# A cross attention's outputs with the latent values as weights in two column groups, probabilities normalised before their transposition

**Profiler page.** One profiled execution on the slowest core, in us unless ns is written; L12 is line 12 of the kernel. 1 busy time (PEld: TensorE's weight loads), 2 busy tenths in 40 slices (PEclk: granted clock), 3 DMA queues, 4 the chain that ended last, 5 costly groups with the idle time before them and its releaser, 6 DMA issues.

```text
span 1563.4 us, 41469 instructions
## 1 busy us (share of the span) xinstructions
PE 1411.4 (90%) x16706; PEld 1172.8 (75%) x16706; DVE 966.3 (62%) x3696; ACT 742.5 (47%) x2134; POOL 385.1 (25%) x616
## 2 busy tenths in 40 slices
PE   5688998989999898999989899998989999898946
PEld 3467796868869696886969688796968779695835
DVE  5655757666575766656575765657576665755533
ACT  1254535546453554645354464645445454534421
POOL 2031405032140503223050412305041230503010
PEclk8799999999999999999999999999999999997977
DMA  9400101010010101001010100101010000000000
GB/s 278 160 32 1 33 4 33 2 35 3 5 33 5 32 2 34 3 4 33 4 33 1 35 3 5 33 4 33 1 35 2 11 26 5 3 5 1 2 5 5
DMA packets 29126, 38.44 MB, mean 25 GB/s; under 512 B 12926, under 2 KB 23080, under 8 KB 28936
## 3 DMA queue, kind: packets, MB, share of 16 engines
q1 hardware_dynamic: 28936, 35.80, 7.4%
HBM read 33.69 MB, written 2.10 MB: 23 GB/s over the span
## 4 chain that ended last, share of the span: by engine, by line
PE 65%; DVE 16%; ACT 13%; issue 4%; POOL 1%; DMA 1%; SPq 1%; POOLq 0%; DVEq 0%
PE psx L531 28%; PE psx L748 5%; PE psx L948 5%; PE psx L884 5%; PE psx L816 3%; PE psx L695 3%; PE psx L754 2%; PE psx L742 2%; PE psx L623 2%; ACT LB L1057 2%; ACT LA L988 2%; PE psx L576 2%; DVE LA L1244 1%; PE psx L733 1%; ACT mask L1036 1%
## 5 line engine op out<-in xcount | busy, mean ns | idle before, releaser
L1057 ACT ACTIVATE LB<-LB,stat_b 128x257 f32<-128x257 f32 x256 | 128.5, 504 | 110.1 <-DVE stat_b L1355 109.1
L1355 DVE CUSTOM_DVE_ANT_0 LB<-mask,psx 128x257 f32<-128x257 f32 x256 | 104.8, 420 | 70.1 <-PE psx L748 69.6
L748 PE MATMUL psx<-LB 128*128 128x257 f32 x512 | 140.0, 396 | 1.3 <-DVE XN_b L1372 1.0
L419 POOL TENSOR_TENSOR ve_c<-ve_c,mhalf 128x1 f32<-128x1 f32 x32 | 17.3, 539 | 475.8 <-DVE ve_c L1225 475.8
L531 PE MATMUL psx<-KR,LB 128*128 128x64 f32 x1024 | 130.2, 270 | 0.8 <-DVE XN_b L1372 0.7
L531 PEld LDWEIGHTS psx<-KR,LB 128*128 128x128 f32 x1024 | 124.9, 192 | 2.0 <-issue 0.7
L884 PEld LDWEIGHTS psx<-LC 32*32 32x32 f32 x7680 | 85.1, 109 | 44.9 <-issue 19.7
L884 PE MATMUL psx<-LC 32*32 32x32 f32 x7680 | 103.1, 198 | 10.2 <-DVE LC L1488 3.4
L419 POOL TENSOR_TENSOR ve_a<-ve_a,mhalf 128x1 f32<-128x1 f32 x64 | 35.2, 550 | 264.6 <-DVE ve_a L1225 263.4
L531 PE MATMUL psx<-W1m,XNT_c 128*128 128x176 f32 x512 | 100.1, 318 | 0.0
L531 PE MATMUL psx<-XNT_a,W 128*128 128x128 f32 x768 | 97.9, 278 | 1.6 <-DVE LA L1317 1.1
(11 more groups left out here) (256 smaller groups left out, 3280.6 us busy)
## 6 DMA issues: line engine op xcount, KB each, us to landing
CT<-in_ctxT SPq DMA_DIRECT2D x32, 514.0 KB, 4.5
xin<-in_x SPq DMA_DIRECT2D x16, 128.0 KB, 4.7
LB<-in_W_o SPq DMA_DIRECT2D x1, 2048.0 KB, 11.1
out<-XC SPq DMA_DIRECT2D x16, 128.0 KB, 1.7
W1m<-in_W1T SPq DMA_DIRECT2D x1, 1408.0 KB, 6.4
W2m<-in_W2T SPq DMA_DIRECT2D x1, 1408.0 KB, 10.4
W3m<-in_W3T SPq DMA_DIRECT2D x1, 1408.0 KB, 14.0
segi<-in_itok SPq DMA_DIRECT2D x64, 0.5 KB, 3.8
```

What stands on the lines that cost most here:

```text
L419: pool.tensor_tensor(ve[lane][:, 1:2], ve[lane][:, 0:1], mhalf[:, 0:1], ALU.pow).then_inc(s[f"ln_rstd_{lane}"], 1)
L748: mm(PB[:, q, 0:T], QT[:, b, (2 * pb + q) * P:(2 * pb + q + 1) * P], KT[:, b], start=True, stop=True).then_inc(s["s_ps"], 1)
L1057: act.activation(EX[k % 2][:, q], EX[k % 2][:, q], ACT.Exp, bias=stat["b"][:, m:m + 1], scale=-1.0, accum_out=stat["b"][:, m + 2:m + 3]).t ...
L1355: dve.tensor_tensor_reduce(EX[k % 2][:, q], mask[:, k // 2], PB[:, q, 0:T], -1.0, 3e38, ADD, ALU.min, stat["b"][:, m:m + 1]).then_inc(s["s ...
```

**Old kernel.**

| what | value |
|---|---|
| measured time, median of 3 | 1567.48 us |
| profiled execution, its own time | 1565.23 us |
| its span in the profile | 1563.4 us |
| TensorE matmuls busy | 1411.4 us (90%) |
| TensorE weight loads busy | 1172.8 us (75%) |
| VectorE busy | 966.3 us (62%) |
| ScalarE busy | 742.5 us (47%) |
| GpSimd busy | 385.1 us (25%) |
| chain that ended last | TensorE 65%, VectorE 16%, ScalarE 13% |
| granted TensorE clock, mean | 0.951 |

**Reference program.**

```python
kv_c = kv @ W_kvc                                    # 257 x 64, latent keys and values
scores = (q_nope . k_nope + q_rope . k_rope) * scale # 16 heads x 32 queries x 257 keys
scores = where((k_ids <= seg) & (k_ids >= seg - 8), scores, -1e30)
attn = softmax(scores, axis=-1)
v = (kv_c @ W_uv).reshape(b, lk, H, HD)
out = einsum('bhqk,bkhd->bqhd', attn, v).reshape(b, lq, H * HD) @ W_o
```

**Modification.** The probabilities are multiplied by the reciprocal of their sum before they are transposed. The last key's probabilities are transposed too, by a separate small transposition into two partitions, and copied to SBUF (EL). In the output product, the latent values are now the weights (64 columns, one row pair's half in columns 0 to 63 of the array, the other's in 64 to 127), and the transposed probabilities are streamed; the result appears transposed. The last key is added by a matmul with two contracted rows, whose weights VL hold its latent values block-diagonally. VectorE's work on the outputs and the transposition of the result are gone. The list of turns is rewritten, with a turn n for the multiplication and without oT_last.

```diff
--- before.py
+++ after.py
...
-        ones4 = sb("ones4", [BT, P])
+        ones4 = sb("ones4", [BT, 2])
...
+        VL = sb("VL", [2, BT, 2, KVC])
...
-        VL = view(LB, 1028, BT, KVC)
+        EL = [LB[0:2, 1028 + k * P:1028 + (k + 1) * P] for k in range(2)]
...
-        OC = [XN["b"][:, k * P:(k + 1) * P] for k in range(2)]
...
-                mm(PB[:, 2, P:P + BT * KVC], ones4[:], KLm.rearrange("p a b -> p (a b)"), start=True,
+                mm(PB[0:2, 2, P:P + BT * KVC], ones4[:], KLm.rearrange("p a b -> p (a b)"), start=True,
                    stop=True).then_inc(s["kT_ps"], 1)
...
@@ -749,49 +747,47 @@
                        start=True, stop=True).then_inc(s["s_ps"], 1)
 
                 def probs_T(k, q):
-                    pe.wait_ge(s["e"], nth(t, 2 * k + q, 2 * STEPS))
                     for tc in range(2):
                         last = tr(PB[:, 2, (2 * q + tc) * P:(2 * q + tc + 1) * P], EX[k % 2][:, q, tc * P:(tc + 1) * P], ident)
                     if q == 1:
-                        last.then_inc(s["pT_ps"], 1)
+                        if k + 1 < STEPS:
+                            pe.wait_ge(s["s_max"], nth(t, 2 * k + 2, 2 * STEPS))
+                        tr(PB[0:2, 0, SPARE:SPARE + P], EX[k % 2][:, :, T - 1], ident).then_inc(s["pT_ps"], 1)
 
                 def outputs(k):
+                    pe.wait_ge(s["pT"], nth(t, k, STEPS))
+                    pe.wait_ge(s["left"], nth(t, k, STEPS))
                     if k + 2 < STEPS:
-                        pe.wait_ge(s["s_max"], nth(t, 2 * k + 4, 2 * STEPS))
-                    else:
-                        pe.wait_ge(s["o_sum"], nth(t, k - 1, STEPS))
-                    for q in range(2):
-                        last = chunks(PB[:, 0, SPARE_O + q * KVC:SPARE_O + (q + 1) * KVC], lambda tc: PT[k % 2][:, 2 * q + tc],
-                                      lambda tc: KR[u][:, 2 * (k // 2) + tc, 0:KVC], 2)
-                    last.then_inc(s["o_ps"], 1)
-
-                def output_T(k):
-                    pe.wait_ge(s["oc"], nth(t, k, STEPS))
-                    if k + 3 < STEPS:
-                        pe.wait_ge(s["s_max"], nth(t, 2 * k + 7, 2 * STEPS))
-                    elif k + 1 < STEPS:
+                        pe.wait_ge(s["s_max"], nth(t, 2 * k + 5, 2 * STEPS))
+                    elif k > 0:
                         pe.wait_ge(s["oT"], nth(t, k - 1, STEPS))
-                    tr(PB[:, 1 if k < STEPS - 1 else 2, SPARE:SPARE + P], OC[k % 2], ident).then_inc(s["oT_ps"], 1)
+                    for tc in range(2):
+                        for q in range(2):
+                            mm(PB[q * KVC:(q + 1) * KVC, 1, SPARE:SPARE + P], KR[u][:, 2 * (k // 2) + tc, 0:KVC],
+                               PT[k % 2][:, 2 * q + tc], start=tc == 0, stop=False, tile_position=(0, q * KVC))
+                    mm(PB[:, 1, SPARE:SPARE + P], VL[:, k // 2].rearrange("p q n -> p (q n)"), EL[k % 2],
+                       start=False, stop=True).then_inc(s["o_ps"], 1)
 
                 for k in range(-1, STEPS):
                     if k + 1 < STEPS:
                         yield f"b.s{k + 1}"
                         if k < 0:
                             pe.wait_ge(s["qT"], nth(t, 1, 4))
-                        elif k < 2:
+                        elif k < 1:
                             pe.wait_ge(s["s_max"], nth(t, 2 * k, 2 * STEPS))
                         else:
-                            pe.wait_ge(s["o_sum"], nth(t, k - 2, STEPS))
+                            pe.wait_ge(s["left"], nth(t, k - 1, STEPS))
                         scores(k + 1, 0)
                         if k < 0:
                             pe.wait_ge(s["qT"], nth(t, 3, 4))
-                        elif k < 3:
+                        elif k < 2:
                             pe.wait_ge(s["s_max"], nth(t, 2 * k + 1, 2 * STEPS))
                         else:
-                            pe.wait_ge(s["oT"], nth(t, k - 3, STEPS))
+                            pe.wait_ge(s["oT"], nth(t, k - 2, STEPS))
                         scores(k + 1, 1)
                     if k >= 0:
                         yield f"b.p{k}"
+                        pe.wait_ge(s["probs"], nth(t, k, STEPS))
                         if k > 0:
                             pe.wait_ge(s["pT"], nth(t, k - 1, STEPS))
                         probs_T(k, 0)
@@ -800,14 +796,8 @@
                     if k > 0:
                         yield f"b.o{k - 1}"
                         outputs(k - 1)
-                        if k > 1:
-                            output_T(k - 2)
                 yield f"b.o{STEPS - 1}"
-                pe.wait_ge(s["pT"], nth(t, STEPS - 1, STEPS))
                 outputs(STEPS - 1)
-                output_T(STEPS - 2)
-                yield "b.oT_last"
-                output_T(STEPS - 1)
                 for hp in range(XH // 2):
                     if hp % 4 == 0:
                         yield f"b.up{hp // 4}"
@@ -1027,7 +1017,10 @@
                 yield "b.kleftT"
                 act.wait_ge(s["kT_ps"], nth(t, 2, 3))
                 act.copy(KT[:, :, T - 1:T], PB[:, 2, 0:BT].unsqueeze(2))
-                act.copy(VL.rearrange("p b n -> p (b n)"), PB[:, 2, P:P + BT * KVC]).then_inc(s["kT"], 1)
+                for q in range(2):
+                    last = act.activation(VL[:, :, q], PB[0:2, 2, P:P + BT * KVC].rearrange("p (b n) -> p b n", b=BT), ACT.Copy,
+                                          scale=ident[0:2, q:q + 1])
+                last.then_inc(s["kT"], 1)
                 yield "b.mask"
                 act.wait_ge(s["segf"], nth(t))
                 if t > 0:
@@ -1058,10 +1051,10 @@
                                    accum_out=stat["b"][:, m + 2:m + 3]).then_inc(s["e"], 1)
 
                 def output_T(k):
-                    act.wait_ge(s["oT_ps"], nth(t, k, STEPS))
+                    act.wait_ge(s["o_ps"], nth(t, k, STEPS))
                     b, pb = divmod(k, 2)
                     act.copy(OT[:, 4 * pb:4 * pb + 4, b * S:(b + 1) * S],
-                             PB[:, 1 if k < STEPS - 1 else 2, SPARE:SPARE + P].rearrange("p (j s) -> p j s", s=S)).then_inc(s["oT"], 1)
+                             PB[:, 1, SPARE:SPARE + P].rearrange("p (j s) -> p j s", s=S)).then_inc(s["oT"], 1)
 
                 for k in range(-1, STEPS):
                     if k + 1 < STEPS:
@@ -1074,12 +1067,10 @@
                         if k > 1:
                             act.wait_ge(s["o_ps"], nth(t, k - 2, STEPS))
                         act.copy(PT[k % 2].rearrange("p a n -> p (a n)"), PB[:, 2]).then_inc(s["pT"], 1)
-                    if k > 1:
+                    if k > 0:
                         yield f"b.o{k - 1}"
-                        output_T(k - 2)
+                        output_T(k - 1)
                 yield f"b.o{STEPS - 1}"
-                output_T(STEPS - 2)
-                yield "b.oT_last"
                 output_T(STEPS - 1)
 
             def lane_c(t):
@@ -1351,33 +1342,25 @@
                     if k == 0 and q == 0:
                         dve.wait_ge(s["maskb"], nth(t))
                     if k > 1 and q == 0:
-                        dve.wait_ge(s["o_left"], nth(t, k - 2, STEPS))
+                        dve.wait_ge(s["pT_ps"], nth(t, k - 2, STEPS))
                     dve.tensor_tensor_reduce(EX[k % 2][:, q], mask[:, k // 2], PB[:, q, 0:T], -1.0, 3e38, ADD, ALU.min,
                                              stat["b"][:, m:m + 1]).then_inc(s["s_max"], 1)
 
-                def sums(k):
+                def normalize(k):
                     m = 4 * (k % 2)
                     dve.wait_ge(s["e"], nth(t, 2 * k + 1, 2 * STEPS))
-                    dve.tensor_copy(stat["b"][:, 16 + m:18 + m], EX[k % 2][:, :, T - 1]).then_inc(s["o_left"], 1)
+                    dve.reciprocal(stat["b"][:, 8 + m:10 + m], stat["b"][:, m + 2:m + 4]).then_inc(s["o_rinv"], 1)
+                    dve.wait_ge(s["o_rinv"], nth(t, k, STEPS))
+                    dve.tensor_tensor(EX[k % 2], EX[k % 2], stat["b"][:, 8 + m:10 + m].unsqueeze(2).to_broadcast([P, 2, T]),
+                                      MUL).then_inc(s["probs"], 1)
+
+                def left(k):
+                    dve.wait_ge(s["pT_ps"], nth(t, k, STEPS))
                     if k > 1:
-                        dve.wait_ge(s["oc"], nth(t, k - 2, STEPS))
-                    dve.reciprocal(stat["b"][:, 8 + m:10 + m], stat["b"][:, m + 2:m + 4]).then_inc(s["o_rinv"], 1)
-
-                def outputs(k):
-
-                    m = 4 * (k % 2)
-                    dve.wait_ge(s["o_ps"], nth(t, k, STEPS))
-                    dve.wait_ge(s["o_left"], nth(t, k, STEPS))
-                    for q in range(2):
-                        last = dve.scalar_tensor_tensor(OC[k % 2][:, q * KVC:(q + 1) * KVC], VL[:, k // 2],
-                                                        stat["b"][:, 16 + m + q:17 + m + q],
```

(47 more changed lines are left out.)

**Predicted.** TensorE was taken to bound the kernel where the change acts: 0.15 us less per step, 128 times, gives 19 us, of which about three quarters, 14 us, should show. Forecast 1553 us, range 1530 to 1578.

**Effect.** Slower: a run takes 7.1% more time than it did.

The changed kernel takes 1677.49 us, median of four runs (1673.58 to 1682.37), against 1566.68 us beside it: a ratio of 1.0709, 95% interval 1.0667 to 1.0751. It is 111 us slower, 6.9 us for each of the 16 tiles. The granted clock is the same (0.950, was 0.951).

A forecast was written before the change was run, and what follows sets the result against it.

The forecast's parts named there:

- TensorE sets the time in the attention steps: From 744 to 782 us the chain of waits stays on TensorE, attention steps interleaved with the experts' matmuls.
- the three quarters assumed: Share of TensorE's 19 us saving expected to show, 14 us; each tile's first two steps wait on ScalarE and VectorE.
- The two halves of the array overlap: Eight 128-column output instructions, 64 weight columns per half, were to take 0.47 us instead of 0.88 in series.
- The step on TensorE falls from 0.95 to 0.80 us: Output instructions, result transposition and last key's additions per attention step: 0.15 us less, 128 times.
- the gain of 19 us: TensorE's forecast saving over 128 attention steps, at 0.15 us each, before allowing for work off the path.
- VectorE's load stays about equal: Per step VectorE drops 1.01 us and gains a 0.7 to 0.9 us multiplication and a copy of about 0.2 us.
- The new order of turns keeps TensorE fed: Other lanes' work was to fill TensorE while the multiplication stands between exponentials and transpositions; no size given.
- The risk: Multiplication delays transpositions, TensorE idles some 0.3 us in 128 steps, 38 us: 1586 us; slower by over 0.5%: chance 0.21.

**Why the prediction was wrong.**

The forecast was 1553 us, 14 us faster; measured were 1677.5 us, 111 us slower.

**The main cause.** The multiplication of the probabilities was put ahead of their transposition, where TensorE has to wait for it, and the list of turns that was rewritten to hide this wait is dear itself: 88 us with the old work in it. Done alone in the old list (the multiplication of the outputs gone, the rest kept), normalising ahead took the kernel from 1567.7 to 1706.3 us, and TensorE waited 108.0 us for it, a wait that the kernel before did not have. What TensorE waits for is more than the multiplication's own 0.70 us: on VectorE it stands behind the minima of the next step, and those wait for TensorE's next scores. With the multiplication moved ahead of those minima, the same work took 1626.2 us. So 80 of 139 us are the place in VectorE's order; the other 56 to 59 us go with normalising ahead itself.

**The whole sum.** Times in us, by the work done and the list of turns:

| work | old list | new list |
|---|---|---|
| the kernel before | 1567 | 1655.2 |
| new outputs, no multiplication of the probabilities | 1598.8 | 1657.7 |
| the whole change | 1719.6 | 1677.5 |

In the old list the new form of the outputs costs 31 us and the multiplication ahead of the transpositions 121 us more. In the new list the wait for the multiplication is 19.0 us instead of 93.7, and leaving it out gives only 20 us back. But the new list makes the old work 88 us slower, so it brings the whole change only from 1719.6 to 1677.5 us. The parts do not add up in one order: in the changed kernel as it stands, most of the 111 us comes with the list and not with the wait, and the list is there for the sake of the wait.

Point by point:

1. *TensorE sets the time in the attention steps.* Right. When the last key's instructions, 0.61 us in each step, were left out of the changed kernel together with VectorE's copy for them, TensorE's busy time fell by 65 us and the kernel's time by 60: more than the three quarters assumed.

2. *The two halves of the array overlap.* Right. The eight output instructions take 0.59 us where they took 0.84. In the trace the two of a pair, one in each half, start 0.007 us apart, and the next pair 0.10 us later; on average that is (0.59 - 0.20) / 7 = 0.056 us, close to the 0.059 estimated from pairs in the preparation.

3. *The step on TensorE falls from 0.95 to 0.80 us.* This failed. Without the four transpositions it is 1.20 us (0.20 + 0.59 + 0.41) and not 0.80. Three terms were mis-sized: the small transposition takes 0.20 and not 0.11 us, the last key's two instructions 0.41 and not 0.22, the eight 0.59 and not 0.47. The 0.11 us of neighbours of one shape was used for instructions after which the shape of the array changes. In the traces the distance to the next start is then 0.20 us: from the small transposition to the 64-column instructions, from those to the two-row ones, and from those to full ones. Where the small transposition was followed by full 128 x 128 instructions, it took 0.11 us. The second instruction of the new shape starts late too: in the first column pair by 0.05 us, in the pair with two contracted rows by 0.10 us (0.213 from the first to the second). Full 128 x 128 instructions right behind a change show the same 0.213 us, so the pair's 0.41 us is no sign that two contracted rows are slow. The Trainium skill, "TensorEngine Tiling (Array Packing)", Key Properties, says that a change of tiling mode drains the engine; the trace agrees, with 0.09 us more ahead of each change in a step and 0.05 to 0.10 us more behind it. In place of the gain of 19 us, the new outputs alone made the kernel 31 us slower.

4. *VectorE's load stays about equal.* Right: 987 us for 966. The multiplication takes 0.695 us (0.7 to 0.9 was forecast), the copy of the last key 0.28 us (0.2).

5. *The new order of turns keeps TensorE fed.* This is the step that failed most. It did not follow the chain through VectorE's order, and it put the price of the new list at nothing without a reason. The risk was named, but as 0.3 us in each of 128 steps, 38 us and 1586 us. With normalising ahead alone in the old list the wait is 0.96 us at each of 112 waits. In the changed kernel it is 19.0 us in all, less than the 38 named, because the new list puts other work between scores and transpositions; but TensorE is idle for 214 us there (span less busy time), where it was idle for 152. The old work played in the new list took 1655.2 us, 88 us more, of which 17.8 us are a wait for the last transposition that the new work does not have, and 14 us are a longer wait of lane a's transpositions for their exponentials. And without the multiplication the changed kernel in its new list still took 1657.7 us, against 1598.8 us for the new outputs in the old list (where each pair of transpositions waits for its own exponential alone).

What stays open: what else in the new list costs the old work the rest of the 88 us; and how much of the 56 to 59 us is the multiplication's 0.70 us itself, and how much is that both halves of a step must now be ready before its first transposition. And no run tried the changed kernel with the multiplication ahead of the next minima, or a list made for that.

**What to carry to other kernels.**

Before an element-wise pass moves ahead of a TensorE operation, follow the chain through that engine's order: what stands ahead of the pass in its queue, and what that in turn waits for. Equal busy time says nothing here: with the whole change in the old list, 18 us more of VectorE's time (983.9 for 966.3) came with 94 us of waiting on TensorE. With the normalisation alone, moving the pass ahead of two instructions gave 80 us back. When instructions of several array shapes take turns in a loop, price each by the distance to the next start where the shape changes, not by neighbours of its own kind; and price a rewritten list of turns by itself, with the old work in it: here it cost 88 us.

**What the runs showed of the hardware that was not expected.**

- A change of the array's shape between TensorE instructions lengthened the distance to the next start from 0.11 to 0.20 us (128 streamed columns, full clock), and the second instruction of the new shape was 0.05 to 0.10 us late as well. By these distances, an estimate for the three changes in a step is 0.09 + 0.05 + 0.10 + 0.10 + 0.09 = 0.43 us of its 1.20 us, about what the overlap of the halves saved (four pairs at 0.11 us against 0.84 us).
- A matmul with two contracted rows between instructions of other shapes is no cheaper than a full one. Its two instructions of 128 columns took 0.41 us, where two full ones among their own kind take 0.22; but full ones right behind a change of shape have the same 0.213 us from the first to the second, so the trace gives no sign that the two rows are what is slow.
- A VectorE copy from PSUM of two partitions by 128 elements took 276 ns, about as long as a multiplication over 128 partitions by 128 elements (292 ns in the kernel before).
